# Reordered normalizations, gate steps and tile prefetch in a float32 convolution and mixture-of-experts kernel

## The chip, the cores and the metric

The kernel runs on one core of a Trainium2 chip, in float32 throughout. The metric is the device time of one launch in microseconds (us); lower is better. The engines are TensorE (PE: matmuls; PEld is its weight load), VectorE (DVE), ScalarE (ACT), GpSimd (POOL) and SyncE (SP, which only issues DMAs here).

## The reference

The input x is 4 x 512 x 128, the taps t are 512 x 128.

```python
x = x + conv(layernorm(x), t)     # causal convolution over the 512 positions: rfft, product, irfft, length 1024
h = layernorm(x).reshape(2048, 128)
logits = h @ gate_w + gate_b      # 8 experts
pb = softmax(logits); sel = top1(pb); weights = pb * sel
for e in range(8):
    out += weights[:, e, None] * (gelu(h @ w1[e] + b1[e]) @ w2[e] + b2[e])   # exact gelu, 128 -> 512 -> 128
x = x + out
```

Each token uses one expert only, so only that expert's part has to be computed.

## The kernel before

**Layout.** The 2048 positions are 16 column groups of 128 tokens: two halves of the sequence (k = 0, 1), each with S = 2 interleaved parts and four batches. A "group of tokens" c = 0 to 3 in the second phase is one (k, part) with its four batches, 512 tokens.

**First phase, the convolution.** Each half of x is normalized (`xn`), transformed by matmuls with a matrix of cosines and sines (`transform`, L705; for the second half `x1_spectrum(kt, ri)`), multiplied by the spectrum of the taps on DVE (`x0_times`, `x1_times_re`, `x1_times_im`), the real and imaginary parts summed (`add_parts` on POOL and DVE), and brought back by matmuls (`inverse`, L743). x is normalized in four loads n = 0 to 3 of four groups each. DVE takes mean and variance (`stats_x`), POOL takes variance to the power -1/2 (`inv_sqrt`, L364) and the product with the mean (`nmr`), and then ACT normalizes `ON_ACT[n]` of the four groups and DVE the rest (`normalize_x` on either). ACT also copies the taps' spectrum out of PSUM (`taps_out`, L305), negates a part (L311, `neg_done`), and makes `t_alt` (L314, L315), from which POOL makes `k1`. DVE's products wait for `neg_done` and `t_copied`.

**Gate.** For each group c, `sum_x1` adds the convolution to x (L520) and takes statistics, `stats_x1` their aggregate, POOL the rstd (`inv_sqrt_x1`); PE transposes the rows and makes the `gate_logits` (L759); DVE's `choose(c)` (L536 to L549) finds each token's expert and a running count; PE's `ranks(c)` (L769 to L773) gives each token's rank within its expert; DVE's `weigh(c)` the softmax weight and `place(c)` (L558 to L560) the row `slot` in a table `scratch` in HBM, where each expert has a region; POOL's `scatter(c)` (L398) writes the four times 128 rows there with indirect DMAs. `rows_out[0]` counts the scatters of groups 0 and 1, `rows_out[1]` those of 2 and 3.

**Second phase, tiles.** A tile is 128 rows of one expert. Tiles 0 to 7 (`FIXED`) are the first 128 rows of each expert and need only groups 0 and 1. Then 14 moving tiles 8 to 21 follow (and 8 more under a condition that these inputs do not meet); where each begins (`tfirst`), its expert (`eidx`) and how many there are (`usedi`) is worked out on DVE by `plan()` (L571 to L588). For each tile SP loads rows (`xs`, L250) and w1 (`wst`, L255; eight buffers); DVE normalizes (`normalize_rows`, L611), PE transposes (L818), DVE copies (`transposed`, L621), PE multiplies by w1 (`hidden`, L826), ACT applies gelu (L349), PE multiplies by w2 (`project`, L836), DVE weighs and adds (`finish`, L598, L604), and POOL scatters the result to the output (L421).

**What sets the order.** Every engine runs its own instructions in the order written, and waits on semaphores; there is no scheduler. SP's loads of registers (`first_row`, `value_load`) and its DMA issues are one queue. POOL runs the small powers, the `add_parts` and all the indirect DMAs in one queue. `keep_warm(n)` is n matmuls of ones into a spare bank. Each float32 matmul of the code shows as two in the profile (x8 for four).

Of the kernel before, what the change touches and what calls it, by code (L numbers as in the profile page):

```python
# [24 lines left out]
HG = G // BLK  # L25
# [8 lines left out]
FIXED = NE  # L34
MOVING = (HG * P + (HG - 1) * P + NE * (P - 1)) // P
TILES = FIXED + MOVING
# [1 line left out]

NOB = 8
NW = 8  # L40
AHEAD = 3
NX = 4
WARM = 9
ON_ACT = (1, 4, 4, 4)

M_ID, M_RANK, M_ALT, M_PICK, M_CARRY = 0, P, 2 * P, 2 * P + 2, 2 * P + 2 + NE * B
M_IOTA = M_CARRY + NE * (B + 1)
# [6 lines left out]
def build(nc, x, taps, gate_w, gate_b, w1, b1, w2, b2, fwd, inv, misc, tok, out):  # L54
    with ExitStack() as ctx:
# [143 lines left out]
        def tiles_used(eng):  # L199
            eng.wait_ge(eidx_done, 1)  # L200
            return eng.value_load(usedi[0:1, 0:1], min_val=0, max_val=MOVING)
# [10 lines left out]
        @block.sync  # L212
        def _(sp):
            xv = x.rearrange("b (k p s) d -> k p b (s d)", k=BLK, s=S)

            def load_x(k, h):
                sp.dma_start(x_sb[:, k, 2 * h:2 * h + 2].rearrange("p b s d -> p b (s d)"),
                             xv[k, :, 2 * h:2 * h + 2, :]).then_inc(x_in[k][h], 16)

            def load_fwd(kt):  # L220
                n = S * 2 * P
                sp.dma_start(fwd_sb[:, kt].rearrange("p b c d -> p (b c d)"), fwd[:, kt * n:(kt + 1) * n]
                             ).then_inc(fwd_in[kt], 16)

            load_fwd(0)
            load_x(0, 0)
            load_fwd(1)
            load_x(0, 1)
            load_x(1, 0)
            load_x(1, 1)  # L230
            sp.dma_start(inv_sb.rearrange("p a b c d -> p (a b c d)"), inv).then_inc(inv_in, 16)
            sp.wait_ge(blank_set, 2)
            sp.dma_start(scratch.ap().rearrange("(e r) c -> r e c", e=NE)[0:P],
                         blank[:].unsqueeze(1).to_broadcast([P, NE, ROW])).then_inc(blanks_out, 16)
            sp.dma_start(b2_sb.rearrange("p e d -> p (e d)"),
                         b2.rearrange("e d -> (e d)").partition_broadcast(P)).then_inc(b2_in, 16)
            for u in range(FIXED):
                sp.dma_start(wst[:, u].rearrange("p c q -> p (c q)"), w1[u]).then_inc(wst_in[u], 16)
            sp.dma_start(w2_sb.rearrange("p e c d -> p (e c) d"),
                         w2.rearrange("e (c p) d -> p (e c) d", c=C)).then_inc(w2_in, 16)  # L240

            sp.wait_ge(rows_out[0], 16 * HG)
            for u in range(FIXED):
                sp.dma_start(xs[:, u, :], scratch[u * REGION:u * REGION + P, :]).then_inc(xs_in[u], 16)

            def first_row(u):
                return sp.value_load(tfirst[u - FIXED:u - FIXED + 1, 0:1], min_val=0, max_val=BLANK)

            def load_rows(u, r):
                sp.dma_start(xs[:, u, :], scratch[bass.ds(r, P), :]).then_inc(xs_in[u], 16)  # L250

            def load_w1(u, r):

                sp.wait_ge(h_psum, u - NW + 1)
                sp.dma_start(wst[:, u % NW].rearrange("p c q -> p (c q)"),  # L255
                             w1[bass.ds(r // REGION, 1)].rearrange("e d f -> d (e f)")).then_inc(wst_in[u % NW], 16)

            def load_tile(u):
                r = first_row(u)
                load_rows(u, r)  # L260
                load_w1(u, r)

            def stores_done(end):
                for n in range(NOB):
                    sp.wait_ge(o_out[n], 16 * len(range(n, end, NOB)))


            sp.wait_ge(tfirst_done, 1)
            r = {}
            for u in range(FIXED, FIXED + AHEAD):  # L270
                r[u] = first_row(u)
                load_w1(u, r[u])
            sp.wait_ge(rows_out[1], 16 * HG)
            for u in range(FIXED, FIXED + AHEAD):
                load_rows(u, r[u])
            for u in range(FIXED + AHEAD, CORE):
                load_tile(u)
            used = tiles_used(sp)
            stores_done(CORE)
            with sp.If(used > CORE - FIXED):  # L280
                for u in range(CORE, TILES):
                    load_tile(u)
                stores_done(TILES)

        @block.scalar
        def _(act):
# [16 lines left out]
            def taps_out(kt):  # L303
                act.wait_ge(t_spec, kt + 1)
                nc.scalar.activation(ts[:, kt, :, ::2, :], ps[:, 6 + kt, :].rearrange("p (k r d) -> p k r d", k=BLK, r=2),  # L305
                                     ACT.Copy).then_inc(t_copied, 1)

            normalize_x(0)
            taps_out(0)
            taps_out(1)  # L310
            nc.scalar.activation(ts[:, :, 0, 1, :], ps[:, 6:8, D:2 * D], ACT.Copy, scale=-1.0).then_inc(neg_done, 1)  # L311
            act.wait_ge(misc_in, 16)
            act.wait_ge(t_copied, KT)
            nc.scalar.activation(t_alt[:, :, 0:2, :], ts[:, :, 0, ::2, :], ACT.Copy, scale=alt).then_inc(alt_done, 1)  # L314
            nc.scalar.activation(t_alt[:, :, 2, :], ts[:, :, 0, 0, :], ACT.Copy, scale=nalt).then_inc(alt_done, 1)  # L315
            normalize_x(1)
            normalize_x(2)
            normalize_x(3)
            act.wait_ge(b1_psum, 1)
# [109 lines left out]
        def _(dve):  # L429
# [187 lines left out]
            def transposed(u):  # L617
                dve.wait_ge(xsT_psum, u + 1)
                if u >= NX:
                    dve.wait_ge(h_psum, u - NX + 1)  # L620
                nc.vector.tensor_copy(xsT[:, u % NX, :], ps[:, u % 2, 0:P]).then_inc(xsT_done, 1)  # L621
# [24 lines left out]
                        mask_rows()  # L646

            def tiles():

                dve.wait_ge(b2_in, 16)  # L650
                normalize_rows(0)
                normalize_rows(1)
                transposed(0)
                place(2)
                transposed(1)
                normalize_rows(2)
                choose(3)
                weigh(3)
                onward(0, FIXED - 3, CORE)

                transposed(FIXED - 1)
                finish(FIXED - 4)
                finish(FIXED - 3)
                normalize_rows(FIXED)
                transposed(FIXED)
                finish(FIXED - 2)
                normalize_rows(FIXED + 1)
                normalize_rows(FIXED + 2)
                transposed(FIXED + 1)
                used = tiles_used(dve)  # L670
                onward(FIXED, CORE, CORE)
                finish(CORE - 1)
                with dve.If(used > CORE - FIXED):
                    into(CORE, TILES)
                    onward(CORE, TILES, TILES)
                    finish(TILES - 1)
# [16 lines left out]
            add_parts(1).then_inc(y1b_spec[1], 1)  # L693
            restart()
            make_x1(2)
            make_x1(3)
            choose(2)
            weigh(2)
            tiles()

        @block.tensor
        def _(pe):
# [84 lines left out]
            gate_logits(0)  # L787
            transposes(1)
            x1_spectrum(1, 1)
            ranks(0)  # L790
            gate_logits(1)

            pe.wait_ge(x0k1, 4)
            pe.wait_ge(y1a_spec[1], 1)
# [12 lines left out]
            transposes(3)  # L807
            keep_warm(3)
            gate_logits(3)
            ranks(2)  # L810
            keep_warm(2)
            pe.wait_ge(w2_in, 16)

            def transpose_rows(u):
# [106 lines left out]
```

## Time and profile before

| | |
|---|---|
| Time, median of 3 runs | 105.59 us (105.37 to 107.25) |
| Profiled execution: time, span | 105.59 us, 103.8 us |
| Busy: PE, PEld | 93.8 us (90%), 77.0 us (74%) |
| Busy: DVE, POOL, ACT | 71.5 us (69%), 63.1 us (61%), 38.8 us (37%) |
| Granted TensorE clock, mean | 0.989 |
| Chain that ended last: PE, DMA, DVE, POOL | 61%, 10%, 8%, 6% |

The time is the span plus 1.8 us that lie around it. An engine's busy time is a sum over the span; what it is worth is read from the chain and from the waits at each stage.

### The profile page before, as it was taken

Reading aid. Unit: us, or ns where it says so; the run is one execution under the profiler, and the core shown is the slowest. Engines: PE = TensorE matmul, PEld = TensorE weight load, DVE = VectorE, ACT = ScalarE, POOL = GpSimd, SP = SyncE. Lnnn points to the kernel's source line nnn. Section 1 sums busy time; section 2 is a strip of 40 time slices with the busy share of each in tenths; the row PEclk is TensorE's granted clock in tenths of the full one; section 3 lists DMA queues with packets and bytes.
Section 4 is the critical chain, followed back from the end, with each engine's and each line's share of the span. In section 5 each row is a group of like instructions: output and inputs, shape, how many; then the busy total and the mean of one; then the engine's idle time right before and its main releaser. Section 6 shows DMA issues by size and latency. Waiting matters only on the chain.

```text
span 103.8 us, 2331 instructions
## 1 busy us (share of the span) xinstructions
PE 93.8 (90%) x601; PEld 77.0 (74%) x601; DVE 71.5 (69%) x283; ACT 38.8 (37%) x119; POOL 63.1 (61%) x71
## 2 busy tenths in 40 slices
PE   6999979999999999999987999969999999999600
PEld 6998857444466754458877999969999999999500
DVE  0067998999997799389887797546676586665500
ACT  0406795000022000003119746644475575674400
POOL 2013789999694287777337777877334644645750
PEclk9999999999999999999999999999999999999995
DMA  2979999999500001110531118657766756711100
GB/s 62 333 219 374 253 266 393 372 303 291 161 2 0 0 26 52 52 52 26 141 74 52 55 55 178 218 147 191 231 168 226 204 144 191 238 34 35 56 22 9
DMA packets 12209, 15.33 MB, mean 148 GB/s; under 512 B 2019, under 2 KB 7303, under 8 KB 12192
## 3 DMA queue, kind: packets, MB, share of 16 engines
q1 hardware_dynamic: 10080, 12.52, 42.2%
q0 software_dynamic: 1216, 2.14, 6.0%
q10 hardware_dynamic: 896, 0.48, 1.6%
q8 instruction: 7, 0.11, 0.5%
q14 instruction: 10, 0.08, 0.3%
HBM read 12.45 MB, written 3.06 MB: 149 GB/s over the span
## 4 chain that ended last, share of the span: by engine, by line
PE 61%; DMA 10%; DVE 8%; POOL 6%; issue 6%; ACT 4%; POOLq 1%; SPq 0%; DVEq 0%
PE ps L743 17%; PE ps L836 12%; PE ps L826 10%; PE ps L705 10%; DMA x_sb<-in_L_attn_x_dram 4%; DMA scratch<-rows,slot 4%; PE ps L759 4%; POOL scratch L398 3%; PE ps L818 2%; POOL rstd L364 2%; PE ps L764 2%; PE ps L751 2%; DMA xs<-scratch 2%; DVE st L440 2%; ACT xn L300 2%
## 5 line engine op out<-in xcount | busy, mean ns | idle before, releaser
L349 ACT ACTIVATE hT<-ps,b_sb 128x128 f32<-128x128 f32 x88 | 25.0, 369 | 16.5 <-PE ps L826 16.5
L836 PE MATMUL ps<-w_sb,hT 128*128 (+1 forms) x176 | 23.4, 277 | 0.5 <-ACT hT L349 0.5
L826 PE MATMUL ps<-xsT,wst 128*128 128x128 f32 x176 | 23.5, 277 | 0.2 <-DVE xsT L621 0.2
L398 POOL DMA_INDIRECT scratch<-rows,slot x16 | 17.0, 1066 | 10.8 <-DVE slot L560 6.5
L836 PEld LDWEIGHTS ps<-w_sb,hT 128*128 128x128 f32 x176 | 21.5, 192 | 0.6 <-ACT hT L349 0.5
L826 PEld LDWEIGHTS ps<-xsT,wst 128*128 128x128 f32 x176 | 21.4, 192 | 0.4 <-DVE xsT L621 0.4
L421 POOL DMA_INDIRECT out_dram<-ob,idx x14 | 13.8, 982 | 11.4 <-DVE ob L604 9.9
L743 PE MATMUL ps<-pr,inv_sb 128*128 128x512 f32 x40 | 18.0, 599 | 0.0
L705 PE MATMUL ps<-xn,fwd_sb 128*128 128x256 f32 (+1 forms) x48 | 14.9, 456 | 1.0 <-ACT xn L300 0.7
L743 PEld LDWEIGHTS ps<-pr,inv_sb 128*128 128x128 f32 x40 | 7.4, 190 | 8.9 <-issue 8.1
L705 PEld LDWEIGHTS ps<-xn,fwd_sb 128*128 128x128 f32 x48 | 8.7, 190 | 4.6 <-issue 2.4
L324 ACT ACTIVATE xT<-ps 128x512 f32<-128x512 f32 x4 | 2.4, 598 | 25.5 <-PE ps L751 25.5
L598 DVE SCALAR_TENSOR_TENSOR yb<-b_sb,xs 128x128 f32<-128x128 f32 x22 | 7.7, 349 | 6.1 <-issue 6.1
L380 POOL TENSOR_TENSOR pr<-pr 128x1024 f32<-128x1024 f32 x5 | 11.7, 2360 | 0.1
L421 POOL DMA_INDIRECT out_dram<-ob,xs x8 | 8.0, 1002 | 3.8 <-DVE ob L604 1.9
L604 DVE SCALAR_TENSOR_TENSOR ob<-ps,xs,yb 128x128 f32<-128x128 f32 x22 | 7.7, 351 | 2.6 <-PE ps L836 1.3
L364 POOL TENSOR_TENSOR rstd<-var,half 128x4 f32<-128x4 f32 x4 | 4.1, 1020 | 8.7 <-DVE nmr L456 8.7
L611 DVE TENSOR_SCALAR xsn<-xs 128x128 f32<-128x128 f32 x22 | 7.6, 350 | 1.9 <-DMA xs<-scratch 1.1
L621 DVE COPY xsT<-ps 128x128 f32<-128x128 f32 x22 | 6.3, 288 | 3.5 <-PE ps L818 3.3
L440 DVE BATCH_NORM_STATS2 st<-x_sb 128x6 f32<-128x128 f32 x16 | 3.5, 279 | 5.7 <-DMA x_sb<-in_L_attn_x_dram 5.7
L818 PE MATMUL ps<-misc_sb,xsn 128*128 128x128 f32 x22 | 6.2, 287 | 0.8 <-DVE xsn L611 0.8
L300 ACT ACTIVATE xn<-x_sb,nmr,rstd 128x128 f32<-128x128 f32 x13 | 5.2, 481 | 4.1 <-POOL nmr L366 4.1
(97 smaller groups left out, 108.4 us busy)
## 6 DMA issues: line engine op xcount, KB each, us to landing
wst<-in_L_ffn_w_dram SPq DMA_DIRECT2D x22, 256.0 KB, 4.2
xs<-scratch SPq DMA_DIRECT2D x22, 66.0 KB, 2.3
x_sb<-in_L_attn_x_dram SPq DMA_DIRECT2D x4, 256.0 KB, 6.8
scratch<-blank SPq DMA_DIRECT2D x1, 528.0 KB, 11.9
fwd_sb<-in_fwd_dram SPq DMA_DIRECT2D x2, 256.0 KB, 4.0
inv_sb<-in_inv_dram SPq DMA_DIRECT2D x1, 512.0 KB, 9.4
b_sb<-in_L_ffn_b_dram SPq DMA_DIRECT2D x1, 512.0 KB, 12.0
t_sb<-in_L_attn_t_dram ACTq DMA_DIRECT2D x1, 256.0 KB, 3.8
```

Source lines behind the costliest of these rows:

```text
L349: nc.scalar.activation(hT[:, par, c, :], ps[:, 4 + par, c * P:(c + 1) * P], ACT.Gelu, bias=b1_sb[:, one(e), c]).then_inc(h_done, 1)
L380: nc.gpsimd.tensor_tensor(pr[:, kt, term, 0], pr[:, kt, term, 0], pr[:, kt, term, 1], ALU.add).then_inc(done, 1)
L398: nc.gpsimd.indirect_dma_start(out=scratch.ap(), out_offset=bass.IndirectOffsetOnAxis(ap=slot[:, g:g + 1], axis=0), in_=rows[:, g, :], in_ ...
L421: nc.gpsimd.indirect_dma_start(out=out, out_offset=bass.IndirectOffsetOnAxis(ap=to, axis=0), in_=ob[:, t % NOB, :], in_offset=None, bounds ...
L598: nc.vector.scalar_tensor_tensor(yb[:, par, :].unsqueeze(1), b2_sb[:, one(e), :], w, xs[:, t, 0:D].unsqueeze(1), ALU.mult, ALU.add).then_i ...
L604: nc.vector.scalar_tensor_tensor(ob[:, par, :], ps[:, 6 + t % 2, 0:D], w, yb[:, par, :], ALU.mult, ALU.add).then_inc(o_done, 1)
L611: nc.vector.tensor_scalar(xsn[:, u % NX, :], xs[:, u, 0:D], xs[:, u, RSTD:RSTD + 1], xs[:, u, MR:MR + 1], ALU.mult, ALU.subtract).then_inc ...
L705: last = nc.tensor.matmul(dst, fwd_sb[:, kt, s, ri, :], rhs[s], start=(s == 0), stop=(s == S - 1))
L743: last = nc.tensor.matmul(ps[:, bank[c], :], inv_sb[:, kt, ri, c % S, :], pr[:, kt, term, 0, ri, :], start=first and ri == 0, stop=last_on ...
L818: nc.tensor.transpose(ps[:, u % 2, 0:P], xsn[:, u % NX, :], ident).then_inc(xsT_psum, 1)
L826: last = nc.tensor.matmul(ps[:, 4 + u % 2, c * P:(c + 1) * P], wst[:, u % NW, c, :], xsT[:, u % NX, :], start=True, stop=True)
L836: last = nc.tensor.matmul(ps[:, 6 + t % 2, 0:D], hT[:, t % 2, c, :], w2_sb[:, one(e), c, :], start=(c == 0), stop=(c == C - 1))
```

## The change

- ACT normalizes two groups of load 0 (DVE two instead of three), and does load 1 between `taps_out(0)` and `taps_out(1)`, ahead of the negation and of `t_alt`, where it did it behind all of them.
- PE does `gate_logits(1)` ahead of `ranks(0)`; one `keep_warm` matmul is added ahead of `ranks(2)`, and five stand behind it instead of two.
- DVE does `choose(2)` between the two halves of the last group's statistics, and `place(2)` right behind `weigh(2)`, ahead of the first rows of the tiles; those run as `into(0, CORE)`.
- SP loads `usedi` first, then the first rows of four moving tiles together (`AHEAD` 4 instead of 3), then issues their four w1 loads and then, behind `rows_out[1]`, their four row loads. Before, it took one first row, then issued that tile's w1 load, three times over.

```diff
-AHEAD = 3
+AHEAD = 4
-ON_ACT = (1, 4, 4, 4)
+ON_ACT = (2, 4, 4, 4)
 ...
-            sp.wait_ge(tfirst_done, 1)
-            r = {}
-            for u in range(FIXED, FIXED + AHEAD):
-                r[u] = first_row(u)
-                load_w1(u, r[u])
-            sp.wait_ge(rows_out[1], 16 * HG)
-            for u in range(FIXED, FIXED + AHEAD):
-                load_rows(u, r[u])
-            for u in range(FIXED + AHEAD, CORE):
-                load_tile(u)
-            used = tiles_used(sp)
-            stores_done(CORE)
 ...
+            def tiles(first, end):
+                ahead = AHEAD if first == FIXED else 0
+                if ahead:
+
+                    sp.wait_ge(tfirst_done, 1)
+                    r = [first_row(u) for u in range(FIXED, FIXED + ahead)]
+                    for u in range(FIXED, FIXED + ahead):
+                        load_w1(u, r[u - FIXED])
+                    sp.wait_ge(rows_out[1], 16 * HG)
+                    for u in range(FIXED, FIXED + ahead):
+                        load_rows(u, r[u - FIXED])
+                for u in range(max(first, FIXED) + ahead, end):
 ...
+            all_tiles(sp, tiles)
 ...
             normalize_x(0)
             taps_out(0)
+            normalize_x(1)
             taps_out(1)
 ...
-            normalize_x(1)
             normalize_x(2)
 ...
             def tiles():
-
-                dve.wait_ge(b2_in, 16)
-                normalize_rows(0)
-                normalize_rows(1)
-                transposed(0)
-                place(2)
-                transposed(1)
-                normalize_rows(2)
+                into(0, CORE)
                 choose(3)
 ...
             make_x1(2)
-            make_x1(3)
+            link(sum_x1(3))
             choose(2)
+            stats_x1(3)
             weigh(2)
+            place(2)
+            dve.wait_ge(b2_in, 16)
             tiles()
 ...
             x1_spectrum(1, 1)
+            gate_logits(1)
             ranks(0)
-            gate_logits(1)
 ...
             gate_logits(3)
+            keep_warm(1)
             ranks(2)
-            keep_warm(2)
+            keep_warm(5)
```

The line numbers of the changed kernel are 6 lower in ACT's, POOL's and most of DVE's code and 9 or 10 lower in PE's.

ScalarE at the front of the kernel, from the first `xn` to `b1_sb`. Before:

```order
L300 ACTIVATE xn<-x_sb,nmr,rstd 128x128
L305 ACTIVATE ts<-ps 128x2x2x128 x2
L311 ACTIVATE ts<-ps 128x2x128
L314 ACTIVATE t_alt<-ts,misc_sb 128x2x256
L315 ACTIVATE t_alt<-ts,misc_sb 128x2x128
L300 ACTIVATE xn<-x_sb,nmr,rstd 128x128 x12
L320 ACTIVATE b_sb<-ps 128x32
```

And after:

```order
L294 ACTIVATE xn<-x_sb,nmr,rstd 128x128 x2
L299 ACTIVATE ts<-ps 128x2x2x128
L294 ACTIVATE xn<-x_sb,nmr,rstd 128x128 x4
L299 ACTIVATE ts<-ps 128x2x2x128
L306 ACTIVATE ts<-ps 128x2x128
L309 ACTIVATE t_alt<-ts,misc_sb 128x2x256
L310 ACTIVATE t_alt<-ts,misc_sb 128x2x128
L294 ACTIVATE xn<-x_sb,nmr,rstd 128x128 x8
```

Four `xn` moved ahead of the second `ts` copy and of all that follows it.

TensorE in the middle of the kernel, from the transposes of group 1 to the inverse blocks of groups 2 and 3. Before:

```order
L751 MATMUL ps<-misc_sb,rows 128x128 x4
L705 MATMUL ps<-xn,fwd_sb 128x512 x2
L769 MATMUL ps<-oh,misc_sb 128x32
L771 MATMUL ps<-cum,ones_sb 128x32
L759 MATMUL ps<-gwc,xT 128x8 x4
L743 MATMUL ps<-pr,inv_sb 128x512 x4
```

And after:

```order
L741 MATMUL ps<-misc_sb,rows 128x128 x4
L695 MATMUL ps<-xn,fwd_sb 128x512 x2
L749 MATMUL ps<-gwc,xT 128x8 x4
L759 MATMUL ps<-oh,misc_sb 128x32
L761 MATMUL ps<-cum,ones_sb 128x32
L733 MATMUL ps<-pr,inv_sb 128x512 x4
```

The four gate products (`gwc`) went ahead of the two rank products (`oh`, `cum`) of group 0.

SyncE between the row loads of the fixed tiles and the first row load of a moving tile. Before (the second and third tile repeat the four rows from TENSOR_LOAD on):

```order
L244 DMA xs<-scratch 128x132 x8
L247 TENSOR_LOAD tfirst
L247 ISA x2
L255 ISA
L255 DMA wst<-in_L_ffn_w_dram 128x512
...
L250 ISA
L250 DMA xs<-scratch 128x132
```

And after (four times TENSOR_LOAD tfirst with its ISA rows, then four times the pair of L255):

```order
L244 DMA xs<-scratch 128x132 x8
L201 TENSOR_LOAD usedi
L201 ISA x2
L247 TENSOR_LOAD tfirst
L247 ISA x2
...
L255 ISA
L255 DMA wst<-in_L_ffn_w_dram 128x512
...
L250 ISA
L250 DMA xs<-scratch 128x132
```

The first w1 load has five register loads ahead of it where it had one, and the first row load four w1 issues where it had three.

## Rows read from the trace of the kernel before

**Rows 1.** Chain that ended last, second phase: start us, us, what
```profile
56.01 1.26 PE ps L836 x8
...
62.38 3.92 DMA scratch<-rows,slot
...
66.47 1.81 DMA xs<-scratch
...
68.31 0.47 DVE xsn L611
```

**Rows 2.** Timeline of PE: start, us, line, operands [idle before <-releaser]
```profile
68.83 0.33 PE L818 MATMUL ps<-misc_sb,xsn 128*128 128x128 f32 x1 [0.80 <-DVE xsn L611]
```

**Rows 3.** Windows: window, us, busy PE PEld DVE ACT POOL, clock, DMA, GB/s
```profile
52.00:56.00 4.00, 3.10 (x23) 2.80 (x23) 3.62 (x20) 2.01 (x5) 1.99 (x2) 1.00 0.26 60
56.00:68.00 12.00, 11.99 (x103) 11.76 (x103) 8.54 (x41) 7.49 (x27) 9.20 (x10) 1.00 0.45 121
```

**Rows 4.** Chain that ended last, front
```profile
8.45 0.86 DVE xn L461 x3
...
13.89 3.72 PE ps L705 x16
...
18.10 3.54 PE ps L705 x8
```

**Rows 5.** Timeline of ACT, front
```profile
9.13 1.06 ACT L305 ACTIVATE ts<-ps 128x512 f32<-128x512 f32 x2
10.09 0.38 ACT L311 ACTIVATE ts<-ps 128x256 f32<-128x256 f32 x1
...
10.96 0.51 ACT L315 ACTIVATE t_alt<-ts,misc_sb 128x256 f32<-128x256 f32 x1
12.19 4.73 ACT L300 ACTIVATE xn<-x_sb,nmr,rstd 128x128 f32<-128x128 f32 x12 [0.72 <-POOL nmr L366]
```

**Rows 6.** Chain that ended last, middle
```profile
21.64 6.87 PE ps L743 x16
...
33.66 0.14 PE ps L769 x2
...
34.02 0.87 PE ps L759 x8
...
39.00 7.14 PE ps L743 x16
```

**Rows 7.** Timeline of DVE, middle
```profile
34.06 0.19 DVE L558 TENSOR_TENSOR pos<-ps,oh 128x32 f32<-128x32 f32 x1
...
35.01 0.20 DVE L536 TENSOR_TENSOR lg<-ps,rows 128x32 f32<-128x32 f32 x1 [0.31 <-PE ps L759]
...
41.16 1.22 DVE L500 TENSOR_TENSOR pr<-pr 128x1024 f32<-128x1024 f32 x1
...
48.69 0.20 DVE L536 TENSOR_TENSOR lg<-ps,rows 128x32 f32<-128x32 f32 x1
...
51.01 0.59 DVE L611 TENSOR_SCALAR xsn<-xs 128x128 f32<-128x128 f32 x2
...
52.50 0.17 DVE L560 CAST slot<-red 128x4 uint32<-128x4 f32 x1
...
53.03 0.20 DVE L536 TENSOR_TENSOR lg<-ps,rows 128x32 f32<-128x32 f32 x1
```

**Rows 8.** Timeline of POOL
```profile
47.04 1.06 POOL L364 TENSOR_TENSOR rows<-var,half 128x4 f32<-128x4 f32 x1
...
53.46 1.03 POOL L398 DMA_INDIRECT scratch<-rows,slot  x1 [3.30 <-DVE slot L560]
```

**Rows 9.** SP: register loads of L247 (ns min/median/max), and timeline of w1 issues
```profile
L247 SPq TENSOR_LOAD <-tfirst x14: 267/273/470, 60.3 to 87.1; - x14
...
61.34 2.64 SPq L255 DMA_DIRECT2D wst<-in_L_ffn_w_dram  x3
```

**Rows 10.** w1 loads (`wst`) issued between 58 and 80 us, issue to landing
```profile
DMA to landing us min/median/max: 2.6/3.2/5.0
```

More of the change, by code:

```diff
@@ L256, in load_w1 @@
                              w1[bass.ds(r // REGION, 1)].rearrange("e d f -> d (e f)")).then_inc(wst_in[u % NW], 16)
[L258 to L265, printed above, removed]
-            sp.wait_ge(tfirst_done, 1)
-            r = {}
-            for u in range(FIXED, FIXED + AHEAD):
-                r[u] = first_row(u)
-                load_w1(u, r[u])
-            sp.wait_ge(rows_out[1], 16 * HG)
-            for u in range(FIXED, FIXED + AHEAD):
-                load_rows(u, r[u])
-            for u in range(FIXED + AHEAD, CORE):
-                load_tile(u)
-            used = tiles_used(sp)
-            stores_done(CORE)
[L280 to L283, printed above, removed]
+            def tiles(first, end):
[9 more added lines that the diff above has]
+                for u in range(max(first, FIXED) + ahead, end):
+                    r = first_row(u)
+                    load_rows(u, r)
+                    load_w1(u, r)
+                if end > FIXED:
+                    for n in range(NOB):
+                        sp.wait_ge(o_out[n], 16 * len(range(n, end, NOB)))
+            all_tiles(sp, tiles)
         @block.scalar
```

## The prediction

> **What bounds the kernel now.** I read the chain that ended last first. From 14 us on it is nearly all TensorE, with one long piece that is not: at 62.38 us it is the last scatter of token rows, at 66.47 the load of tile 8 out of the scratch table, at 68.31 DVE's normalization, and at 68.83 TensorE goes on [rows 1]. TensorE's timeline has 0.80 us of idle time ahead of that instruction [rows 2]; it had finished its eight fixed tiles at 68.03. Then the table of windows: from 56 to 68 PE is busy 11.99 of 12 us at a granted clock of 1.00 (the 2.4 GHz level), between 52 and 56 only 3.10 of 4 [rows 3]. TensorE's order is the bound, and all that the change can win is in small holes: about 0.3 us before 13.89, 0.9 between 52 and 56, 0.8 at 68. The change has no cheaper arithmetic. Last, the timelines of ACT, DVE, POOL and SP around the moved steps. All times below are of the profiled execution (span 103.8, time 105.59, also the median of the three runs).
>
> **Part 1, ACT at the front.** One xn tile moves from DVE to ACT. DVE's three start 0.26 us apart (0.86 for three, each 0.34 long) [rows 4], so its next statistics, the second rstd and with it ACT's four xn of load 1 come 0.26 earlier: PE's second block starts at 13.63 instead of 13.89. That is the gain. The cost: ACT now waits for load 1 with half of the taps' work still ahead of it. ACT's twelve xn take 4.73 us, 0.39 each [rows 5]. After: load 1 from 11.93 to 13.50; then the second taps copy, the negation and the two t_alt, which took from 9.61 (the middle of the pair at 9.13) to 11.47, so 1.8 us [rows 5]: to 15.3; then eight xn at 0.39, the last 0.1 longer: 18.45. Before they were done at 16.92. PE needs them for x1_spectrum(0), begun at 18.10 [rows 4]. It now begins at 18.5, and a block that starts after a wait took 3.72 us where a dense one took 3.54 [rows 4], so it ends at 22.2 instead of 21.64: **+0.5**. Bounds: -0.26 (ACT hidden, only the gain left) to +1.2 (eight xn at their full 0.48). I take the pitch, as twelve in a row show it. DVE's products start when the negation is done, 13.50 + 0.48 + 0.38 = 14.35 instead of 13.61 [rows 5]; they feed POOL's sums, which finish 0.75 later, but PE comes to them 0.5 later too and after 3.4 us of other inverse blocks: hidden.
>
> **Part 2, gate_logits(1) ahead of ranks(0).** Times of before; the 0.5 is added at the end. ranks(0) took 33.66 to 34.02, gate_logits(1) 0.87 to 34.89 [rows 6]. Swapped, ranks(0) ends at 34.89 too, so DVE's place(0) begins at 34.93 instead of 34.06 (+0.87). choose(1), which the swap serves, still stands behind place(0) on DVE: 34.93 + 0.55 = 35.48 instead of 35.01 [rows 7], +0.47. All of DVE's work to 42.38 follows, at its end the sum for y1b_spec[1] (L500, start 41.16) [rows 7]. PE waits for it: the sixteen matmuls from 39.00 took 7.14 where the same sixteen took 6.87 [rows 6]. So PE ends this block 0.47 later: **+0.5** more (bounds: 0, if a gap hides it, to +0.87).
>
> **Part 3, POOL and the third group of tokens.** slot(0) is 0.87 late, and POOL then runs eight scatters without a pause into the rstd of group 2 at 47.04 [rows 8], which has no idle time before it. It moves to 47.91 and ends at 48.97. choose(2) began at 48.69 [rows 7]; moved ahead of the last statistics it would start at 48.41 but for this, and now starts at 49.0. Its ten small steps, the statistics (0.5), weigh(2), then place(2), which now needs keep_warm(1) and ranks(2) on PE (51.9): slot(2) is written at 52.55, against 52.67 (cast at 52.50) [rows 7]. But nmr(3), whose variance now comes behind choose(2), is ready at 52.9 only. So the scatters of groups 2 and 3 start at about 53.5, as before (53.46) [rows 8], plus the 0.5 of part 1: 54.0. The head start of place(2) is **worth nothing** (bounds: -0.6, what slot(2) alone could give without the POOL delay, to +0.3).
>
> **Part 4, entry to the tiles.** Before, the first two row normalizations stood ahead of place(2), at 51.01 [rows 7]; now they stand behind it, and behind the group's delay: 52.45 + 0.5 = 52.95. Then two transposes, a third normalization, and choose(3) at 54.4 instead of 53.03 [rows 7]. From choose(3) to PE's first w2 product there is one chain (exp, table load, Gelu): 53.03 to 56.01 [rows 1, 7]. It moves to **57.4 (+1.4)**. The four added warm matmuls (0.13 to 0.27 us each) lie in PE's wait for the normalized rows, which ends at 53.6; without that cover they cost up to 0.9. From 56.01 PE was dense to 68.03 [rows 2]; now to 69.4. Up to here 0.8 of the 1.4 eats the old hole: end +0.6.
>
> **Part 5, SP.** tfirst comes at 60.3 + 1.4 = 61.7. Before, SP took one first row, issued its w1 load (61.34), and so on, 1.15 us apart [rows 9]. Now it first loads `used`, then four first rows, then issues four w1 loads, and only then the row load of tile 8. A register load took 0.27 us in the median and 0.47 at its longest [rows 9]; with its checks I count 0.55, the first 0.8. So: 61.8 + 0.8 + 2.2 + 0.2 = 65.0 for the first w1 load, three more at 1.15 - 0.55 = 0.6 each: 66.8, the row load at 67.4. Before it was 66.47, set by the scatter, which landed 3.92 us after its start [rows 1]. The last scatter now starts at 63.0 and lands by 66.9 at the latest: **SP is last**, not the scatter. The load takes 1.81 [rows 1]; I add 0.25 for the w1 load just ahead of it: 69.45. DVE and semaphores 0.55 [rows 1]: PE at 70.0, against 68.83. **+1.2**, of which 0.6 is beyond PE's own lateness. From 70 on PE is dense as before, its clock at 1.00 (no idle time of the new order is longer than the 0.80 and the 0.9 that left the clock alone before [rows 2, 3]), and loading one tile further ahead wins nothing where nothing waits.
>
> The page "DMA: Bandwidth & Descriptors" of the Trainium skill, section "Latency and other measured facts", gives a floor of about 600 ns to a tensor_load. The rows have 0.27 to 0.47 here [rows 9]. By that floor the five loads would add some 1.6 us more and the time would be 108.4; I go by the rows.
>
> **Sum**: 105.59 + 1.2 = 106.8 us (span 105.0).
>
> **Rivals.**
> *The row load waits in the DMA queue (slower).* Tile 8's rows are queued 0.6 us behind four w1 loads of 256 KB that leave close together. w1 loads landed 2.6 to 5.0 us after issue [rows 10]. If the rows land only with the fourth, 66.8 + 4.2 = 71.0 (between the middle and the longest), PE starts at 71.55: +2.7, 108.3; at 5.0 it is +3.5, 109.1. It passes 2% from a landing at 70.4, 3.6 us after the w1 issue. For it: the median landing of a w1 load, 3.2, is already close to that. Against it: the scatters, which shared the engines with the w1 loads before, are then over. 0.20.
> The same page of the Trainium skill ("Queues, rings and completion order") says that each DMA engine takes a ring's descriptors in order, which is this rival's mechanism; no row before shows a row load right behind four w1 loads.
> *SP is in time.* If register loads overlap, or w1 issues take 0.35, PE's density alone counts: +0.6, 106.2. 0.15.
> *The early delays are hidden, the scatters gain.* ACT's xn end before PE asks, the swap costs DVE nothing, place(2) comes 0.6 earlier: the hole at 68 closes by half, 105.2. Against it: both sums above come from pitches of many rows. 0.14.
> *Every hole closes* (0.3 + 0.9 + 0.8, [rows 1, 3]): 103.6, just short of 2%. More than that: 0.03.
>
> **How the numbers follow.** The forecast's own case (106.4 to 107.6) has 0.48. About 2% (2.1 us: 103.5 and 107.7) is what a measurement of this kernel can tell from no change. Slower than that is the queue rival and the worst of part 1: 0.23. Faster 0.03. Within 0.74. The range takes in the hidden case and the queue rival's middle: 105.3 to 108.4.
>
> **What would show it.** In the profile after: x1_spectrum(0) waits for ACT's xn at 18.5, no wait there before; choose(1) starts about 1.0 later (35.9 to 36.1); the rstd of group 2 about 1.4 later; the first w2 product at 57.4; the first w1 load of tile 8 at 65 and its row load at 67.4, with the scatter landed before it; PE's hole at 69.4 to 70.0. I am wrong if PE is not waiting at 18.5 or if SP reaches the row load before the scatter lands; and wrong by more if the row load takes over 3 us.

## The result and the profile after

The changed kernel takes 110.59 us (median; 109.58 to 111.81), the kernel before 105.53 beside it: ratio 1.038, 95% interval 1.030 to 1.046. (Ratios, here and below, are taken over the undisturbed executions alone, medians and ranges over all that ran side by side.) It is clearly slower, and slower than the forecast of 106.8 and its range allowed. The profiled execution took 109.49 us, span 107.6, so 3.8 us more of span than before.

The chain that ended last, in the changed kernel (columns: start us, us, what; L695, L733, L817, L827 are the old L705, L743, L826, L836):

```profile
15.79 3.09 ACT xn L294 x8
18.88 0.04 issue
18.92 3.70 PE ps L695 x8
...
42.64 1.24 DVE pr L494
43.87 0.04 issue
43.92 3.70 PE ps L733 x8
...
57.91 1.26 PE ps L827 x8
...
67.90 4.20 DMA xs<-scratch
72.12 0.36 DVE xsn L605
72.48 0.04 issue
72.53 0.33 PE ps L809
```

Read against the rows of before: x1_spectrum(0) starts at 18.92, behind ScalarE's eight xn, where it started at 18.10 [rows 4]. The inverse block that waits for DVE's second sum now ends at 47.62, where it ended at 46.14 [rows 6]. The first w2 product stands at 57.91 instead of 56.01, and the row load of tile 8 takes 4.20 us instead of 1.81 [rows 1]. TensorE's timeline in the changed kernel has the two waits of the first half and the hole in front of tile 8:

```profile
18.92 3.70 PE L695 MATMUL ps<-xn,fwd_sb 128*128 128x512 f32 x8 [0.62 <-ACT xn L294]
...
43.92 3.70 PE L733 MATMUL ps<-pr,inv_sb 128*128 128x512 f32 x8 [0.36 <-DVE pr L494]
...
72.53 0.33 PE L809 MATMUL ps<-misc_sb,xsn 128*128 128x128 f32 x1 [2.51 <-DVE xsn L605]
```

The hole was 0.80 us [rows 2] and is 2.51. In windows (window, its length, busy PE, PEld, DVE, ACT, POOL, granted clock, DMA share, GB/s) the DMA engines are busy 0.97 to 1.04 of its two full microseconds:

```profile
69.00:70.00 1.00, 1.00 (x10) 0.83 (x8) 0.35 (x1) 0.42 (x2) 0.69 (x2) 1.00 0.86 227
70.00:71.00 1.00, 0.02 (x1) 0.00 (x0) 0.00 (x0) 0.94 (x4) 0.80 (x1) 1.00 1.04 370
71.00:72.00 1.00, 0.00 (x0) 0.00 (x0) 0.00 (x0) 0.20 (x1) 0.90 (x1) 1.00 0.97 275
```

The timeline of SP's queue says what they carry: four w1 loads issued within 2 us, and right behind them the row loads. The last scatter, started at 63.38, had landed 2.4 us later, at 65.8: nothing but SP's own order held the row load back for the next 2.1 us.

```profile
65.67 2.03 SPq L255 DMA_DIRECT2D wst<-in_L_ffn_w_dram  x4
67.90 3.08 SPq L250 DMA_DIRECT2D xs<-scratch  x5
```

The packets show the same. A row is one packet of 528 bytes, a row of w1 one of 2 KB. Packets in 67.9 to 70.1, and in 70.1 to 71.0:

```profile
DMA packets 338, 0.61 MB, mean 275 GB/s; under 512 B 54, under 2 KB 55, under 8 KB 337
...
DMA packets 327, 0.34 MB, mean 382 GB/s; under 512 B 44, under 2 KB 225, under 8 KB 327
```

In the 2.2 us after the row load was issued only one packet of 512 bytes to 2 KB moved (55 less 54), in the next 0.9 us 181. The fourth w1 load, issued at 67.37, landed at 71.77, and the row load 0.33 us behind it, at 72.10.

From 72.53 to the end TensorE is dense again, as before. The 3.8 us are thus: 0.8 at ScalarE's xn, 0.7 more at the inverse block (1.48 together), 0.4 more to the first w2 product (1.90), and 1.8 more at the hole (72.53 against 68.83: 3.70). A part of the first belongs to this execution and not to the change: its second load of x landed at 9.39 where it had landed at 8.62, and in three kernels below with the same front and an earlier x the wait for xn ends at 18.53 to 18.61.

### The profile page after: what moved, and what is told of

It is laid out like the page before. It is cut to its first block, busy times and chain, and to the rows that moved or that the text cites. A ratio compares the mean times of both kernels' runs of the same rounds, so it can differ in the third digit from the quotient of the medians.

```text
span 107.6 us, 2347 instructions
## 1 busy us (share of the span) xinstructions
PE 95.2 (89%) x609; PEld 78.3 (73%) x609; DVE 71.5 (66%) x282; ACT 39.0 (36%) x120; POOL 62.5 (58%) x71
## 4 chain that ended last, share of the span: by engine, by line
PE 49%; DVE 14%; DMA 11%; ACT 8%; issue 6%; SPq 5%; POOL 2%; POOLq 1%; DVEq 0%
PE ps L827 12%; PE ps L817 10%; PE ps L733 10%; DMA x_sb<-in_L_attn_x_dram 7%; PE ps L695 7%; ACT xn L294 4%; DMA xs<-scratch 4%; PE ps L749 3%; PE ps L754 3%; PE ps L809 2%; PE ps L741 2%; SPq L255 2%; SPq L247 2%; POOL out_dram L415 1%; ACT L333 1%
## 5 line engine op out<-in xcount | busy, mean ns | idle before, releaser
L827 PE MATMUL ps<-w_sb,hT 128*128 (+1 forms) x176 | 23.5, 277 | 0.4 <-ACT hT L343 0.4
L817 PE MATMUL ps<-xsT,wst 128*128 128x128 f32 x176 | 23.4, 276 | 0.2 <-DVE xsT L615 0.2
L827 PEld LDWEIGHTS ps<-w_sb,hT 128*128 128x128 f32 x176 | 21.5, 192 | 0.6 <-ACT hT L343 0.5
L817 PEld LDWEIGHTS ps<-xsT,wst 128*128 128x128 f32 x176 | 21.4, 192 | 0.4 <-DVE xsT L615 0.4
L733 PE MATMUL ps<-pr,inv_sb 128*128 128x512 f32 x40 | 18.1, 599 | 0.4 <-DVE pr L494 0.4
L695 PE MATMUL ps<-xn,fwd_sb 128*128 128x256 f32 (+1 forms) x48 | 14.9, 457 | 1.6 <-ACT xn L294 1.6
L733 PEld LDWEIGHTS ps<-pr,inv_sb 128*128 128x128 f32 x40 | 7.4, 190 | 9.3 <-issue 8.1
L695 PEld LDWEIGHTS ps<-xn,fwd_sb 128*128 128x128 f32 x48 | 8.7, 190 | 5.4 <-issue 2.4
L294 ACT ACTIVATE xn<-x_sb,nmr,rstd 128x128 f32<-128x128 f32 x14 | 5.7, 486 | 5.6 <-POOL nmr L360 5.6
```

Source lines behind the costliest of these rows:

```text
L294: nc.scalar.activation(xng[:, g, :], x_group(g), ACT.Identity, bias=nmr[:, g:g + 1], scale=rstd[:, g:g + 1]).then_inc(xn_act, 1)
L695: last = nc.tensor.matmul(dst, fwd_sb[:, kt, s, ri, :], rhs[s], start=(s == 0), stop=(s == S - 1))
L733: last = nc.tensor.matmul(ps[:, bank[c], :], inv_sb[:, kt, ri, c % S, :], pr[:, kt, term, 0, ri, :], start=first and ri == 0, stop=last_on ...
L817: last = nc.tensor.matmul(ps[:, 4 + u % 2, c * P:(c + 1) * P], wst[:, u % NW, c, :], xsT[:, u % NX, :], start=True, stop=True)
L827: last = nc.tensor.matmul(ps[:, 6 + t % 2, 0:D], hT[:, t % 2, c, :], w2_sb[:, one(e), c, :], start=(c == 0), stop=(c == C - 1))
```

## Experiments

Twelve kernels. The resume time is the start of TensorE's first instruction behind the hole (68.83 before, 72.53 changed); it comes from a profiled execution, as do the span and the row load (from the issue of tile 8's rows to their landing).

| Kernel | median us | ratio (95%) | span | row load, us | TensorE resumes |
|---|---|---|---|---|---|
| SP part alone | 109.3 | 1.031 (1.021 to 1.040) | 107.4 | 4.61 | 71.05 |
| all but SP part | 107.2 | 1.014 (1.006 to 1.023) | 105.3 | 2.85 | 70.23 |
| w1 loads spread | 109.8 | 1.033 (1.021 to 1.046) | 107.4 | 3.83 | 72.40 |
| row load from ScalarE's queue | 108.1 | 1.018 (1.010 to 1.026) | 106.8 | 4.46 | 71.75 |
| before, one tile ahead | 106.6 | 1.004 (0.999 to 1.008) | 104.9 | 2.6 | 68.17, no hole |
| changed, rows ahead of w1 | 106.3 | 1.009 (1.004 to 1.013) | 104.5 | 1.8 | 69.60, no hole |
| ACT part alone | 106.2 | 1.006 (1.002 to 1.010) | 104.7 | 2.13 | 69.69 |
| swap alone | 107.7 | none | 106.2 | 3.0 | 70.94 |
| changed, hole filled | 109.8 | 1.039 (1.034 to 1.043) | 108.0 | 4.91 | 72.90 |
| quarter w1 loads | 107.9 | 1.018 (1.012 to 1.024) | 105.9 | 2.85 | 70.81 |
| before, rows ahead of w1 | 105.7 | 0.996 (0.992 to 0.999) | 104.0 | 1.9 | no hole |
| swap and warm matmuls | 108.6 | 1.024 (1.018 to 1.030) | 106.0 | 1.9 | 70.78 |

Read down the table, the row load goes with how shortly before it the last w1 load was issued. With three w1 loads ahead it took 1.8, 1.9, 2.1, 3.0 and 2.85 us where the last of them had been issued 2.8, 2.5, 2.4, 1.4 and 1.3 us earlier (before; swap and warm; ACT part; swap; all but the SP part). With four of 256 KB ahead, the last 0.5 us earlier, it took 3.8 to 4.9 (w1 loads spread, changed, SP part, hole filled).

**The SP part alone, and all but the SP part.** Two halves of the diff: in the first, before with

```diff
-            for u in range(FIXED, FIXED + AHEAD):
-                r[u] = first_row(u)
-                load_w1(u, r[u])
+                    r = [first_row(u) for u in range(FIXED, FIXED + ahead)]
+                    for u in range(FIXED, FIXED + ahead):
+                        load_w1(u, r[u - FIXED])
```

(and AHEAD 4, usedi first); in the second, the changed kernel with this undone.

> The kernel before with SyncE's part of the change alone (usedi first, four first rows, four w1 loads, then the row loads). Queue theory: the row load of tile 8 lands only behind the four w1 loads that stand ahead of it in SP's queue. It is issued at 65.9 to 66.5 and takes about 4.2 us instead of 1.81, so TensorE resumes at 70.4 to 71.0 instead of 68.83: 1.6 to 2.2 us longer than before, ratio 1.015 to 1.021. Rival, the loss is TensorE's and DVE's order and the SP part only adds its issue time: the load takes 2.0 us, TensorE resumes by 69.0, ratio at most 1.003.

> The changed kernel with SyncE's part put back as before (AHEAD 3, one first row and its w1 load at a time). Queue theory: the row load of tile 8 takes 1.8 to 2.3 us again and lands before TensorE has finished its eight fixed tiles at 70.0; the hole there is under 0.3 us and what is left is the 1.2 us of TensorE's own lateness: ratio 1.010 to 1.016. Rival, the row load is late whatever stands ahead of it, since the group's scatters come later: hole of 1 us or more, ratio over 1.025.

Measured: the SP part alone costs more than its forecast, 1.031, the row load takes 4.61 us (forecast 4.2) and TensorE resumes 2.2 us late; without it TensorE resumes 1.4 us late after a wait of 0.19 us, so 2.2 and 1.4 come to 3.6 of the 3.7 of the whole change. The ratio of the second, 1.014, lies in its forecast, but its row load took 2.85 us where I had given 1.8 to 2.3: the scatters come 1.0 us later than before and the first w1 load 2.0 (63.36 against 61.34), so the w1 loads close up on the row load with SP's old order too. In both, the chain behind the row load (first the SP part alone, then all but it):

```profile
66.02 4.61 DMA xs<-scratch
70.65 0.35 DVE xsn L605
```

```profile
66.96 2.85 DMA xs<-scratch
69.81 0.03 issue
69.83 0.36 DVE xsn L611
```

The excess over 1.021 has its own rows. With the SP part alone the hole is 3.07 us, and TensorE's granted clock is half (the 1.2 GHz level) behind it:

```profile
71.05 0.33 PE L812 MATMUL ps<-misc_sb,xsn 128*128 128x128 f32 x1 [3.07 <-DVE xsn L605]
...
72.44 1.92 PE L820 MATMUL ps<-xsT,wst 128*128 128x128 f32 x8
```

```profile
71.00:72.00 1.00, 0.95 (x7) 0.95 (x8) 0.61 (x3) 0.00 (x0) 0.26 (x1) 0.89 0.84 224
72.00:73.00 1.00, 1.00 (x6) 1.00 (x6) 0.25 (x1) 0.00 (x0) 0.00 (x0) 0.50 0.57 165
73.00:74.00 1.00, 1.00 (x7) 1.00 (x6) 0.75 (x5) 0.00 (x0) 0.10 (x1) 0.50 0.80 254
```

The w1 block there takes 1.92 us instead of 1.06; span and resume time differ by 1.4 us more than in the kernel before (3.6 against 2.2).

**The w1 loads spread.** `r.append(first_row(u))` and `load_w1` in one loop, in the changed kernel.

> The changed kernel, still four tiles ahead and usedi first, but each first row is followed at once by its w1 load, as before. The four w1 loads leave from 64.0 on, 1.1 us apart, and the row load at 67.9 as in the changed kernel. If it is the burst of four (bytes still queued when the row load is issued), the row load takes 2.5 to 3.3 us instead of 4.2 and the time falls by 0.9 to 1.7 us against the changed kernel: ratio 1.022 to 1.030 to before. If only the number of loads ahead counts, or the issue time of the row load, nothing changes: 1.038.

Measured: 3.83 us, resume 72.40, 1.033. The interval overlaps that of the changed kernel. The loads left from 64.17 to 67.61 and the row load still followed 0.5 us behind the last one: spreading them helped by 0.4 us of landing only. The forecast of 2.5 to 3.3 missed: that the last load is so near counts for more than the burst.

**The row load from another queue.**

```diff
+                    if t == 6:
+                        act.wait_ge(rows_out[1], 16 * HG)
+                        act.dma_start(xs[:, FIXED, :], scratch[bass.ds(row8, P), :]).then_inc(xs_in[FIXED], 16)
```

> The changed kernel, but the row load of tile 8 alone is issued by ScalarE, from its own DMA queue, just ahead of the gelu of tile 6 (about 67.3), with its register load one tile earlier. The w1 loads and the rows of tiles 9 to 11 stay in SP's queue. If order in SP's queue holds the rows back, the load from ScalarE's queue takes under 2.6 us though the same w1 bytes are in flight, TensorE goes on at 70.2 or so and the next wait is for tile 9's rows at 72.3: 0.8 to 1.8 us less than the changed kernel. If it is the shared bandwidth of the 16 DMA engines, it takes 3.5 us or more here too and the time stays within 0.5 us.

Measured, the chain of this kernel:

```profile
66.78 0.04 ACTq L343
66.82 0.03 issue
66.85 4.46 DMA xs<-scratch
```

It was issued 1.05 us earlier than in the changed kernel, between the second and the third w1 load, from ScalarE's queue, and took 4.46 us. The landing fits the side of the shared engines (3.5 us or more), the time does not: the ratio fell from 1.038 to 1.018, some 2 us, where that side allowed 0.5. The packets say more. This row load has 144 packets (128 rows and 16 completions), and 137 of them moved between 68.8 and 69.5 (queue: packets, MB, share of the 16 engines' time; q10 is ScalarE's queue, q1 is SP's):

```profile
q1 hardware_dynamic: 57, 0.08, 64.7%
q10 hardware_dynamic: 137, 0.06, 32.7%
q8 instruction: 1, 0.02, 10.6%
```

None moved from 69.5 to 70.1, and the last seven between 70.1 and 70.6:

```profile
q10 hardware_dynamic: 7, 0.00, 5.9%
```

The 10.6% are one instruction packet of 16 KB that held one of the 16 engines for 1.19 us, from 68.97 to 70.16; that the last seven waited behind it fits the times and is inferred. Packets of w1 went on in SP's queue until 72.0, so this load did not wait for the two w1 loads issued behind it, and 4.46 us is not simply the price of w1 bytes. The rows of tile 9, left in SP's queue behind all four w1 loads, landed only at 73.05. Its landing alone would suggest that order in SP's queue plays no part; with the packets, this run does not refute it. It does not show it either, since the load stood ahead of two w1 loads in time as well as in its own queue; a load issued there behind the fourth would have told the two apart. TensorE resumes 0.78 us earlier than in the changed kernel, about what the landing came earlier (71.31 against 72.10); the hole was 1.41 us instead of 2.51, 0.3 of that because TensorE came to it later in this execution.

**A quarter of the bytes.** `w1[..., :, 0:P]` for tiles 8 to 11.

> The changed kernel with the four early w1 loads (tiles 8 to 11) cut to one quarter each: 128 rows of 512 bytes instead of 2 KB, 64 KB each; the rest of those four tiles' w1 is left as it was in the buffers, so four tiles compute with partly wrong weights. Same number of loads and of rows, a quarter of the bytes. Bytes theory: the row load of tile 8 takes 1.8 to 2.8 us instead of 4.2 and TensorE's hole falls from 2.5 us to under 1.2. If the number of loads or descriptors ahead counts, not the bytes: still 3.5 us or more.

Measured: with the same four loads of 128 rows, issued at the same spacing (the whole 0.36 us earlier), the row load takes 2.85 us instead of 4.20 and the hole is 1.16 instead of 2.51:

```profile
67.53 2.85 DMA xs<-scratch
70.41 0.36 DVE xsn L608
```

This kernel leaves three quarters of w1 of tiles 8 to 11 unloaded. Of the 2.4 us above 1.8 a quarter of the bytes takes away 1.35, so more than half goes by the bytes ahead; the 1.05 that stay do not, or belong to the 64 KB that are left. The landing came out a little over the 2.8 that I had set.

**Rows ahead of w1, in the changed kernel.** The wait for `rows_out[1]` and the four `load_rows` moved ahead of the four `load_w1`.

> The changed kernel with SP's four row loads ahead of its four w1 loads. Shared-engines theory: with no w1 bytes in flight the scatters land at 65.8, the row load of tile 8 is issued by 66.0 and takes 1.7 to 2.2 us, so it is there before TensorE asks at 70.0; w1 of tile 8 is issued at 68.2 and needed at 70.9, so at most 0.5 us is lost there: TensorE goes on at 70.0 to 70.5, 2 to 2.5 us less than the changed kernel, ratio 1.012 to 1.019. Rival (the row load is slow after a burst of four small loads in any order, or w1 comes too late): TensorE's holes at 70 to 73 still sum to over 1.5 us, ratio over 1.027.

Measured: the hole is gone, the ratio 1.009, below the forecast. SP's queue and TensorE's chain:

```profile
65.42 1.92 SPq L250 DMA_DIRECT2D xs<-scratch  x4
67.58 2.00 SPq L255 DMA_DIRECT2D wst<-in_L_ffn_w_dram  x4
```

```profile
68.71 0.89 PE ps L817 x8
69.60 0.20 PE ps L809
```

The w1 of tile 8, issued at 67.58, landed in 2.9 us and was there in time. With only the order of eight DMA issues changed, the whole hole of 2.51 us is gone. TensorE resumes 2.9 us earlier; the other 0.4 us are this execution's earlier front (first w2 product at 57.51 instead of 57.91). This is the clearest of the experiments: the same bytes, the same queue.

**The changed kernel with the hole filled.** `keep_warm(11)` between `hidden(FIXED - 1)` and `transpose_rows(FIXED)`.

> The changed kernel with eleven more matmuls of ones on TensorE between hidden(7) and the transpose of tile 8, 0.22 us each, 2.4 us: they fill the hole in which TensorE waits for the rows. Clock theory: what the changed kernel loses beyond its profiled execution (109.49 against a median of 110.59, mean granted clock 0.99 there and 0.977 in the others) is the clock falling to half in or behind that hole in most executions, as in the SP-part-alone profile. Then the filled kernel keeps 1.00 behind the hole and its median is 109.0 to 109.7. Rival, the spread is the row load's landing alone: the median stays at 110.3 to 111.

Measured: median 109.82, the six executions 108.87 to 110.15, mean granted clock 0.984 to 0.996 in all, against 110.59 and, over all 21 executions of the changed kernel, 108.48 to 113.07 with clocks down to 0.964. The six of those with a span under 108.1 have clocks of 0.978 to 0.994, the 15 longer ones 0.964 to 0.981. The profiled execution of the changed kernel is one of the first kind, so its span says nothing of this cost. The filled kernel's median came 0.1 us over the window that I had given, and its ratio, 1.039, is no better than 1.038: by that measure the filling gains nothing. In its profile the filler did not quite reach, since the row load took 4.91 us and TensorE still waited 0.76. The clock goes with the spread, and the two medians differ by 0.8 us, but that the hole lowers the clock in the changed kernel is not shown; shown is one case, the profile of the SP part alone.

**The ACT part alone.** `normalize_x(1)` between the two `taps_out`, ON_ACT (2, 4, 4, 4), in the kernel before.

> The kernel before with ScalarE's part of the change alone (two xn of load 0, load 1 between the taps copies). Theory: TensorE waits for the last xn at 18.0 to 18.9 as in the changed kernel and everything behind it is 0.7 to 0.9 us later: ratio 1.006 to 1.010. Rival: the delay is absorbed in the hole at 68: TensorE resumes at 68.8 still, ratio 1.000 to 1.003.

Measured: 1.006, at the lower edge of the forecast, and the delay is carried to the end (span 104.7, resume 69.69, the hole of 0.81 as before):

```profile
18.80 3.70 PE L705 MATMUL ps<-xn,fwd_sb 128*128 128x512 f32 x8 [0.62 <-ACT xn L300]
```

**The swap alone, and with the warm matmuls.** `gate_logits(1)` ahead of `ranks(0)` in the kernel before; then the same with the change's `keep_warm(1)` and `keep_warm(5)`.

> The kernel before with gate_logits(1) ahead of ranks(0) alone. Theory: place(0) begins 0.9 later, choose(1) 0.5 later, TensorE's inverse block that waits for the second sum ends 0.5 later, and all behind it: 0.4 to 0.7 us more, ratio 1.004 to 1.007. Rival: DVE's 2 us of idle time before the next group's sum hides it, ratio 1.000 to 1.002.

> The kernel before with gate_logits(1) ahead of ranks(0) and, from the change too, the four more warm matmuls around ranks(2). If the swap alone was so slow because TensorE's clock fell between 51 and 58 for want of work, the warm matmuls hold it at 1.00 there and the span comes to 104.2 to 104.6, 0.4 to 0.8 us over before (ratio 1.004 to 1.008). If they have no part in it, the clock falls here too and the ratio is over 1.012.

Measured: for the swap, four executions of 105.78 to 108.08, too unlike for an interval. Its inverse block waits as in the changed kernel, starts at 43.03 and ends at 46.73, 0.59 us later than before where I had 0.5; by that block the forecast holds. But in its profile the clock then falls, between 51 and 58 (windows of the swap alone):

```profile
50.00:51.00 1.00, 0.89 (x9) 0.79 (x8) 0.86 (x5) 0.33 (x2) 0.67 (x2) 1.00 0.65 135
51.00:52.00 1.00, 1.00 (x8) 1.00 (x7) 0.93 (x6) 0.00 (x0) 0.00 (x0) 0.62 0.76 142
52.00:53.00 1.00, 1.00 (x6) 1.00 (x6) 0.18 (x1) 0.00 (x0) 0.00 (x0) 0.50 0.28 66
```

So it can't be priced by its span. TensorE had no idle time over 0.36 us between 20 and that fall, and why the clock fell there is open. It need not be the swap: the mean clock of this execution is 0.950, and the kernel before, without the swap, once took 108.60 us at 0.949 and once 107.17 at 0.952. With the warm matmuls the clock is 1.00 in that stretch of the profile, as my first case had it, and yet the ratio is 1.024, as only the second allowed: neither case came out whole. Part of it is the front: in that profile TensorE's second block, behind ScalarE's xn, started at 14.84 instead of 13.89, 0.95 us that have nothing to do with the edit (the second load of x landed at 10.15 instead of 8.62). Another part is the warm matmuls themselves: in DVE's old order the rows of tile 0 are normalized ahead of place(2), so nothing covers them, and DVE waits over a microsecond for the transpose behind them (DVE's timeline in this kernel):

```profile
54.15 0.29 DVE L621 COPY xsT<-ps 128x128 f32<-128x128 f32 x1 [1.12 <-PE ps L819]
```

Before, this wait was 0.23 us. In the changed kernel it is 0.23 us too, since place(2) stands in front.

**One tile ahead; rows ahead of w1, in the kernel before.** AHEAD 1; and AHEAD 4 with tile 8's w1 load first, then the four row loads behind the scatters, then three w1 loads.

> The kernel before with one tile ahead instead of three: only tile 8's w1 load leaves before the scatters have landed; then its row load, and the later tiles' rows and w1 in turn. Shared-engines theory (row loads and scatters are slowed by whatever w1 bytes are in flight, in any queue): the last scatter lands 2.3 to 2.8 us after its start at 62.4 instead of 3.92, the row load is issued by 65.3 and takes 1.7 to 2.0, so TensorE's hole of 0.80 at 68 closes: 0.6 to 0.8 us less than before, ratio 0.992 to 0.995. Rival: the w1 loads of tiles 9 and 10 now come too late, TensorE waits for them: 0 to 1 us more than before.

> The kernel before; SP issues tile 8's w1 load, loads the first rows of tiles 9 to 11, waits for the scatters, issues four row loads and then the w1 loads of tiles 9 to 11. Shared-engines theory: the scatters land by 65.2, the row load by 67.2, TensorE's hole of 0.80 closes; w1 of tile 9 is issued at 67.3 and lands by 70.8, in time. 0.6 to 0.9 us less than before, ratio 0.991 to 0.995: the fastest of all. Rival: the w1 loads land late, as with one tile ahead, and it comes out even with before.

Measured: both close the hole of 0.80 at 68. With one tile ahead SP then falls behind: TensorE waits 0.71 us at 74.29 for tile 11's rows, which were issued at 69.56 and 4.3 us under way. It comes out even, 1.004 where I had 0.992 to 0.995. Its row load of tile 8 took 2.6 us (forecast 1.7 to 2.0) though its only w1 load had been issued 3.7 us earlier, so 1.8 is not what a row load takes whenever no w1 load is near. With four, one wait is left, 0.55 us for tile 9's w1, issued at 67.63 and 4.4 us under way:

```profile
72.17 1.13 PE L829 MATMUL ps<-xsT,wst 128*128 128x128 f32 x8 [0.55 <-DMA wst<-in_L_ffn_w_dram]
```

Its ratio, 0.996 (0.992 to 0.999), is the only one under 1 here, and a small win, just short of the 0.991 to 0.995 of the expectation; the wait of 0.55 is of the size to account for it, which is argued, not shown.

## Why the prediction was wrong

It forecast 106.8 us, too little to tell from no change, and the kernel is 3.8% slower. The step that failed is that of part 5: "The load takes 1.81 [rows 1]; I add 0.25 for the w1 load just ahead of it: 69.45." The load took 4.20 us, 2.15 more than that, of the 2.5 us by which TensorE resumed later than forecast (72.53 against 70.0). Everything that leads up to this sentence came out nearly as written: SP was last and not the scatter, the first w1 load left at 65.67 (forecast 65.0), the row load at 67.90 (67.4). I took the duration of a load that had three w1 loads 1.15 us apart ahead of it, the last of them 2.8 us earlier, for one that has four at 0.57 ahead and the last 0.5 us earlier. The price stood in the text, as a rival with a chance of 0.20, and its upper figure of 109.1 is near the profiled 109.49. It was that rival's course too: it had the rows land with the fourth w1 load, and they landed 0.33 us behind it. Its mechanism, order within one queue, fits the packets of the changed kernel; the load from ScalarE's queue neither shows nor refutes it. What the runs show is that the w1 loads issued right ahead are the cause: without them in front the load took 1.8 us, with a quarter of their bytes 2.85. I argued against the rival that the scatters would be over. They were (65.8), and it did not help: the w1 loads alone keep the engines busy.

By the other steps:

- **Part 1** (+0.5): the mechanism is right, the size is +0.8. The wait at 18.9 for ScalarE's xn is there, and it stays to the end (ACT part alone, 1.006). The gain of 0.26 at TensorE's second block did not come in the profiled execution: the block started at 14.08, since DVE began its xn 0.27 late and the second x load came only at 9.39. ScalarE's load 1 began at 12.38 where I had 11.93, which is the whole difference between 18.92 and the forecast 18.5. In the profiles of the hole filled, the quarter loads and the rows ahead of w1, with the same front, the second block starts at 13.69 to 13.78 and the wait ends at 18.53 to 18.61, as forecast.
- **Part 2** (+0.5): the mechanism is right, the size +0.66. place(0) waited 1.00 us for the ranks, choose(1) came at 36.49, 1.48 later than before, and TensorE waits for the sum at 43.92.
- **Part 3** (worth nothing): the mechanism is right, the start 0.5 late by what parts 1 and 2 had grown. slot(2) was written at 53.53, but POOL was not free of nmr(3) before 53.95, and the scatters started at 54.46 (forecast 54.0), as POOL's timeline shows:

```profile
48.52 1.05 POOL L358 TENSOR_TENSOR rows<-var,half 128x4 f32<-128x4 f32 x1
...
52.65 1.01 POOL L358 TENSOR_TENSOR rows<-var,half 128x4 f32<-128x4 f32 x1 [2.79 <-DVE var L441]
...
54.46 1.03 POOL L392 DMA_INDIRECT scratch<-rows,slot  x1 [0.51 <-POOL rows L360]
```

- **Part 4** (+1.4 at the first w2 product): +1.9. The chain from choose(3), at 54.94, took the forecast 2.97 us; of the 1.91 us by which it started late, 1.48 are parts 1 and 2 and 0.43 the new order on DVE. The warm matmuls were covered, as said; uncovered they would have cost about 0.9, as the swap with them shows.
- **The two together**: all but the SP part came to 1.014 where the sum of parts 1 to 4 had 1.006 (end +0.6). TensorE ended its fixed tiles 2.0 us late there (70.04 against 68.03), not 1.4, and the old hole took up 0.6 of it (0.80 to 0.19), as the claim was, though not the whole 0.8.
- **The clock.** I wrote that it would stay at 1.00, since no idle time of the new order would be longer than 0.80 and 0.9. The 0.9 was a misreading: it is the sum of several waits between 52 and 56 [rows 3], the longest 0.45. The idle time became 2.51 us; in the profiled execution the clock stayed at 1.00, in 15 of the 21 its mean was 0.964 to 0.981.
- **The register loads.** The Trainium skill's floor of about 600 ns for a tensor_load ("DMA: Bandwidth & Descriptors", "Latency and other measured facts") did not hold against the rows: 0.27 us for each of SP's loads behind the first in the changed kernel too, 0.55 with its checks, as forecast. The chain there:

```profile
63.26 0.27 SPq L247
63.56 0.15 SPq L247
...
63.82 0.27 SPq L247
```

The rule on rings in the same page of the Trainium skill ("Queues, rings and completion order") is that each DMA engine takes a ring's descriptors in order. The trace of the changed kernel agrees: one packet of a row's size in the 2.2 us after the issue, and the landing 0.33 us behind the fourth w1 load. No run here isolates it as the cause.

## What to carry to other kernels

A DMA's time to landing is not a property of the DMA: before reusing a row, compare what was issued ahead of it, how many bytes and how long before. A small load on the critical path goes ahead of a prefetch, not behind it; here the order of eight issues was worth a hole of 2.5 us. And a hole in TensorE's work can be priced twice, once as waiting and once more in the clock behind it, as the 3.07 us of the SP part alone were. Last, a landing time is not yet a cause: the packets between issue and landing can tell another story than the number.

## What the runs showed of the hardware

- A 66 KB row load took 1.8 us ahead of all w1 loads (rows ahead of w1), and also with three of 256 KB ahead of it, the last issued 2.8 us earlier [rows 1, 9]; 2.85 behind four of 64 KB, and 3.8 to 4.9 behind four of 256 KB, the last 0.5 us earlier. Once it took 2.6 with its only w1 load issued 3.7 us earlier (one tile ahead).
- One instruction packet of 16 KB held one of the 16 DMA engines for 1.19 us, in the middle of a row load.
- The last of a group's scatters landed in 2.4 us with no w1 load in flight (changed kernel), in 2.8 with one (rows ahead of w1, in the kernel before) and in 3.92 with three [rows 1].
- A hole of 3.07 us in TensorE's work was followed by some 3 us at a granted clock of 0.50; one of 2.51 us was not, in the profiled execution. Between 51 and 58, in the swap alone, the clock fell to 0.50 with no idle time over 0.36 us ahead of it; the cause is open.
